# Second-half quotients on ScalarE and half of the second residual on GpSimd, in the middle and the tail of a two-layer transformer kernel

## The chip, the cores and the metric

The kernel runs on all 8 cores of one Trainium2 chip. Each core works on two of the sixteen sequences by itself; no data passes between the cores. The metric is the device time of the slowest core, in microseconds (us), as the median of several executions. A profile is one execution, shown for its slowest core (here core 5).

## The reference, cut to what matters

Each sequence has 1024 tokens of 256 channels. Two attentions, each followed by an int8-like feed-forward, are added to the stream:

```
x = x + attention_a(layernorm(x))
x = x + ffn(layernorm(x), rhs)
x = x + attention_b(layernorm(x))
x = x + ffn(layernorm(x), rhs)

def ffn(lhs, rhs):
    lhs_scale = max(max|lhs| over channels, 1e-12) / 127
    rhs_scale = the same over the rows of rhs
    q_lhs = clip(round(lhs / lhs_scale), -127, 127); q_rhs likewise
    return (q_lhs @ q_rhs) * lhs_scale * rhs_scale
```

What the change touches is the quotient `lhs / lhs_scale`, the rounding behind it, and the sum `x + ffn(...)`, the "second residual".

## The kernel before

A core goes through four stages, one after the other: `front_a` with `attend` "A" (the first attention), `middle_and_tail` as the middle ("M" ahead of its tiles' names), `attend` "C" (the second attention), and `middle_and_tail` again as the tail ("T"). The change lies in `middle_and_tail` alone (L1646). It is called with `following` for the middle, where the latents, rotations and split parts of the next attention are made as well, and without it for the tail, which only stores the result.

The stage handles the core's two sequences (items b = 0 and 1, "passes" below) in turn. The tokens of an item lie as 8 tiles of 128 tokens; a "half" is four of them (512 tokens, an area of 128x1024 elements). There is no planner: each engine has its list of calls written out by hand at the end of its block, and runs it in that order. Semaphores between the engines carry the dependences. One pass, by its functions:

- `spread` and `project` (TensorE, L2146 and L2155) and `scale_heads` (VectorE, L1884): the attention's heads are divided by their sums and projected. Both halves of the projection of item 1 are queued on TensorE behind the feed-forward of item 0.
- `first_residual` (VectorE, L1892 and L1895): projection plus input, half by half, with the statistics of the norm. `add_bias` (GpSimd, L222) has added the projection's bias to the input before.
- `deviation` (ScalarE, L2010), `normalise` (VectorE, L1873, first half) and `normalise_last` (ScalarE, L2016, second half): the norm, into `h`.
- `quotients` (VectorE): for each half the largest magnitude (L1905), the scale (L1908), its inverse (L1911), and the quotients `y = h * inv + ROUND` in four instructions, one for each token tile (L1914). ROUND is 1.5 times 2 to the 23rd, so that the f32 sum is rounded to a whole number. Semaphore `s_scale` counts the first three steps of both halves, `s_q` the quotients.
- `rounded` (ScalarE, L2026): takes ROUND off again and writes bf16, one instruction for a half, when `s_q` says that the half is there.
- `turn_operand` (TensorE, L2123): eight transposes for each half, first half 0, then half 1; only then `ffn` (L2131), eight matmuls for each half.
- `clamp_operand` (VectorE, L1922): copies a turned half out of PSUM, clamped to 127.
- `second_residual` (VectorE): eight scalings out of PSUM (L1929), four for each half, then two sums `xo = f + x1` (L1936), one for each half. The sums count in `s_x2`.
- SyncE stores each half of `xo` when its sum is done (L1791 to L1793).

In the middle, `second_norm` then takes the statistics of `xo` (L1855), and the norm, the transposes (`turn_h2`, L2167), the latents, the rotations (`rotate`, L1944 and L1948) and the split into three bf16 parts follow; GpSimd makes the third part (`low_parts`, L1838). VectorE's list puts `rotate(0, 0)` and `left_over(0, 0)` between the clamps and the second residual of item 1. GpSimd's list in the middle is the two memsets of the values, the four `add_bias`, then the `low_parts`; in the tail it has the one memset (L1829) alone. ScalarE's list in the middle has `copy_latents(0)` and `copy_v(0)` between the norm and the rounding of item 1.

The last lines of the functions that the change edits, as they are before:

```
for t in halves[half]:                                                      # quotients, L1913
    i = v.tensor_scalar(y[:, t, :], h[:, t, :], inv[:, t:t + 1], ROUND, ALU.mult, ALU.add)
i.then_inc(s_q, 1)
...
act.wait_ge(s_q, 2 * n + half + 1)                                          # rounded, L2025
act.activation(yb[:, tokens], y[:, tokens], ACT.Identity, bias=unround[:, 0:1]).then_inc(s_yb, 1)
```

Of the kernel before, what the change touches and what calls it, by code (L numbers as in the profile page):

```python
# [13 lines left out]
ALU = mybir.AluOpType  # L14
# [7 lines left out]
P = 128  # L22
# [1623 lines left out]
def middle_and_tail(nc, tag, a, ident, identb, eps, qw, rs, xin, residual, o, inverse, turn, xout, following, B, shared, rest_of,  # L1646
# [4 lines left out]
    with ExitStack() as ctx:  # L1651
# [7 lines left out]
        wo, wo_in = shared.wo, shared.wo_in  # L1659
        iselb, oT, inv_sums = shared.iselb, shared.item, shared.inv_sums  # L1660
        unround = sb("unround", [P, 1], F32)
        x, s_xb = residual.x, residual.biased
        x1 = sb("x1", [P, NT, E], F32)
        h = sb("h", [P, NT, E], F32)
# [68 lines left out]
        s_yT = sem("rounded_copied")  # L1733
        s_f = sem("ffn_mm")
        s_fs = sem("ffn_scaled")
        s_x2 = sem("second_residual")
        s_store = sem("x_stored")
        if following:
            n_weights = 11
# [39 lines left out]
        with nc.Block() as block:  # L1779
            @block.sync  # L1780
            def _(sp):
# [6 lines left out]

                def store(b):
                    for half in range(2):  # L1790
                        sp.wait_ge(s_x2, 2 * b + half + 1)  # L1791
                        tokens = slice(half * NT // 2, (half + 1) * NT // 2)
                        sp.dma_start(xout[b, half * BANK:(half + 1) * BANK].rearrange("(t p) c -> p t c", p=P),  # L1793
                                     xo[:, tokens]).then_inc(s_store, 16)
# [32 lines left out]
            @block.gpsimd  # L1827
            def _(pool):
                pool.memset(unround[:], -ROUND).then_inc(pre, 1)  # L1829
                if following:  # L1830
                    pool.memset(vt[:], 0.0).then_inc(s_blank, 1)
                    pool.wait_ge(s_blank, 1)
                    pool.memset(vt[:, :, :, :, D:D + 1], 1.0).then_inc(pre, 1)
                def low_parts(b):
                    for j in range(3):
                        rows = P if j < 2 else KVH * D
                        pool.wait_ge(s_mid, 3 * b + j + 1)
                        pool.tensor_tensor(parts[0:rows, j, 2], rest[0:rows, j], parts[0:rows, j, 1],  # L1838
                                           ALU.subtract).then_inc(s_cut, 1)

                if following:
                    for b in range(B):
                        for half in range(2):
                            residual.add_bias(pool, shared, turn, b, half)
                    for b in range(B):
                        low_parts(b)

            @block.vector
            def _(v):

                def statistics(src, w, turn, s_src, ready, s_one, s_two):
                    for half in range(2):
                        v.wait_ge(s_src, ready + half - 1)
                        for t in halves[half]:
                            i = v.bn_stats(st[:, w, t, :], src[:, t, :])  # L1855
                    i.then_inc(s_one, 1)
                    aggregate(w, turn, s_one, s_two)
# [42 lines left out]
                def quotients(n):  # L1900
                    wait_past(v, s_yb, 2 * n)
                    for half in range(2):
# [7 lines left out]
                        v.wait_ge(s_scale, 6 * n + 3 * half + 2)  # L1910
                        v.reciprocal(inv[:, tokens], scale[:, tokens]).then_inc(s_scale, 1)  # L1911
                        v.wait_ge(s_scale, 6 * n + 3 * half + 3)
                        for t in halves[half]:  # L1913
                            i = v.tensor_scalar(y[:, t, :], h[:, t, :], inv[:, t:t + 1], ROUND, ALU.mult, ALU.add)  # L1914
                        i.then_inc(s_q, 1)


                def clamp_operand(b, half):
# [6 lines left out]
                def second_residual(b):  # L1925
                    for half in range(2):
                        v.wait_ge(s_f, 2 * b + half + 1)
                        for t in halves[half]:
                            i = v.scalar_tensor_tensor(out=f[:, t, :], in0=ffn_out(b)[:, (t + NT // 2) % NT, :],  # L1929
                                                       scalar=scale[:, t:t + 1], in1=rs[:], op0=ALU.mult, op1=ALU.mult)  # L1930
                        i.then_inc(s_fs, 1)
                    wait_past(v, s_store, 32 * b)
                    for half in range(2):
                        wait_past(v, s_fs, 2 * b + half + 1)
                        tokens = slice(half * NT // 2, (half + 1) * NT // 2)
                        v.tensor_tensor(xo[:, tokens], f[:, tokens], x1[:, tokens], ALU.add).then_inc(s_x2, 1)  # L1936


                def rotate(b, j):
# [22 lines left out]
                    quotients(n)  # L1962

                def second_norm(b):
                    statistics(xo, 1, b, s_x2, 2 * (b + 1), s_stats2, s_aggr2)

                    wait_past(v, s_tr, KE * b)
                    normalise(h2, xo, 1, b, s_sd2, s_rstd2, s_shift2, s_norm2)
# [10 lines left out]
                second_residual(0)  # L1979
                if following:  # L1980
                    second_norm(0)
                v.wait_ge(s_x2, 2)
                first_residual(1)
                quantised(1)
                clamp_operand(1, 0)
# [20 lines left out]
            def _(act):  # L2006
# [14 lines left out]
                def rounded(n):  # L2021
                    wait_past(act, s_tb, 2 * n)
                    for half in range(2):
                        tokens = slice(half * NT // 2, (half + 1) * NT // 2)
                        act.wait_ge(s_q, 2 * n + half + 1)  # L2025
                        act.activation(yb[:, tokens], y[:, tokens], ACT.Identity, bias=unround[:, 0:1]).then_inc(s_yb, 1)  # L2026

# [34 lines left out]
                if following:  # L2062
# [8 lines left out]
                        act.dma_start(wkv[way * KVL:(way + 1) * KVL], a["wkv3"][:, way, :]).then_inc(w_in, 16)  # L2071
                    act.dma_start(rope[:], a["rope"]).then_inc(w_in, 16)
                    residual.load(act, xin, 1)
                act.wait_ge(pre, 2 if following else 1)

                act.activation(first_root[:], eps[:, 0:1], ACT.Sqrt).then_inc(s_table, 1)
                deviation(0, 0, s_aggr, s_sd)
# [240 lines left out]
```

## Time and profile before

| | us |
|---|---|
| median of 3 runs | 1049.42 (1049.07 to 1051.21) |
| the profiled execution, its own time | 1047.16 |
| its span (first to last instruction of core 5) | 1045.4 |
| spans of the 8 cores | 1037.0 to 1045.4 |
| VectorE busy, of the span | 754.0 (72%) |
| ScalarE busy | 638.9 (61%) |
| GpSimd busy | 419.3 (40%) |
| TensorE busy | 882.1 (84%) |

The busy times are those of the whole span and don't tell what bounds the stage of the change. On core 5 the middle lies between 577 and 703 us of the span and the tail between 985 and its end at 1045.4. In the rows below, times are us from the start of the span. A row of a timeline has the start, the length of the group in us, the engine (PE is TensorE, DVE is VectorE, ACT is ScalarE, POOL is GpSimd), the line, the operation, the tile written and the tiles read, the shapes and the count; in square brackets is the idle time of the engine before it and what ended it. Groups of one line that follow each other directly are merged, and may overlap the next by a little, since instructions of an engine overlap at their ends.

### The profile page before, as it was taken

How to read it: one execution, taken by the hardware profiler on the slowest of the kernel's cores; microseconds unless marked ns; L12 is line 12 of the kernel's file. 1: busy time of each engine (PE TensorE's matmuls, PEld its weight loads, DVE VectorE, ACT ScalarE, POOL GpSimd, SP SyncE). 2: the span in 40 equal slices, each digit the busy share in tenths (PEclk: the TensorE clock that was granted, in tenths of full speed). 3: DMA queues.
4: the chain of work that ended last, by engine and by line, in shares of the span. 5: the costliest groups of instructions: out<-in, count | busy, mean ns of one | idle time of the engine just before them, and what ended most of it. 6: DMA issues, size and time to landing. Idle time of an engine off the chain costs nothing. (4 is left out here: it accounts for less than half of the span.)

```text
span 1045.4 us, 19912 instructions; the slowest of 8 cores (1037.0 to 1045.4 us)
## 1 busy us (share of the span) xinstructions
PE 882.1 (84%) x7356; PEld 381.0 (36%) x7356; DVE 754.0 (72%) x1661; ACT 638.9 (61%) x815; POOL 419.3 (40%) x460
## 2 busy tenths in 40 slices
PE   3874879999999999999988476647999999999862
PEld 1552323343333333333322253322344444443341
DVE  3745858787887878787854796669777887783187
ACT  1345648888888888888977123420566566666511
POOL 5235437676766766675566400120011112222100
PEclk9987969999999999999999768656899999998976
DMA  6499872394757273542140610154231433302021
GB/s 156 33 230 224 134 127 50 83 126 104 104 112 95 50 109 59 101 72 54 33 106 3 191 41 0 61 117 100 34 53 44 110 51 51 52 14 59 13 74 51
DMA packets 69285, 85.71 MB, mean 82 GB/s; under 512 B 22771, under 2 KB 42147, under 8 KB 68964
## 3 DMA queue, kind: packets, MB, share of 16 engines
q1 hardware_dynamic: 64516, 80.24, 39.9%
q10 hardware_dynamic: 4176, 3.94, 1.3%
q8 instruction: 58, 0.95, 0.5%
q14 instruction: 39, 0.32, 0.1%
q0 software_dynamic: 496, 0.26, 0.1%
HBM read 61.62 MB, written 21.77 MB: 80 GB/s over the span
## 5 line engine op out<-in xcount | busy, mean ns | idle before, releaser
L1244 POOL TENSOR_TENSOR Anear<-Agates,tabs 128x484 f32<-128x484 f32 (+2 forms) x256 | 240.7, 941 | 153.6 <-DVE Asc L1407 150.0
L1303 ACT ACTIVATE Aprob<-Asc 128x1024 f32<-128x1024 f32 x256 | 261.2, 1021 | 12.5 <-DVE Asc L1407 11.2
L1407 DVE TENSOR_TENSOR Asc<-Asc,Anear 128x484 f32<-128x484 f32 (+2 forms) x256 | 155.8, 609 | 84.0 <-PE Asc L1476 80.7
L1337 DVE TENSOR_REDUCE Cmx<-Cmp 128x1 f32<-128x512 f32 (+3 forms) x276 | 173.9, 659 | 47.3 <-PE Cmp L1559 31.0
L1303 ACT ACTIVATE Cprob<-Csc 128x1024 f32<-128x1024 f32 (+4 forms) x176 | 150.3, 872 | 86.0 <-PE Csc L1468 85.7
L1280 ACT ACTIVATE Aabove<-Amp 128x512 f32<-128x512 f32 x232 | 138.9, 599 | 68.6 <-PE Amp L1510 64.6
L1333 DVE CUSTOM_DVE_ANT_0 Aabove<-Amp,Aabove 128x512 f32<-128x512 f32 x232 | 159.6, 688 | 19.1 <-PE Amp L1527 17.5
L1596 PE MATMUL Aop<-Aprob,values 128*17 128x256 f32 x2048 | 159.7, 385 | 6.6 <-ACT Aprob L1303 6.1
L1216 POOL TENSOR_SCALAR_AFFINE_SELECT Cprob<-Cprob 128x512 f32<-128x512 f32 x64 | 40.6, 634 | 230.8 <-ACT Cprob L1303 230.7
L1486 PE MATMUL Amp<-tabsb,item 128*128 128x242 bf16 (+2 forms) x464 | 102.5, 264 | 19.0 <-POOL item L1224 14.0
L1476 PE MATMUL Asc<-AQA,AKA 99*128 99x512 bf16 (+9 forms) x440 | 97.4, 325 | 1.8 <-ACT Aprob L1303 1.5
L1596 PE MATMUL Cop<-Cprob,next_v 128*17 128x128 f32 (+1 forms) x1728 | 93.7, 315 | 1.3 <-POOL Cprob L1216 1.1
L1556 PE MATMUL Cmp<-CKA,CQA 99*128 99x512 bf16 (+3 forms) x240 | 77.1, 346 | 1.9 <-DVE Cmx L1337 1.3
L1224 POOL TENSOR_TENSOR item<-ident,gall 128x512 bf16<-128x512 f32 x64 | 66.0, 1040 | 18.3 <-DVE Amx L1333 14.0
L1486 PEld LDWEIGHTS Amp<-tabsb,item 128*128 128x128 bf16 x464 | 43.6, 98 | 58.2 <-DVE Amx L1333 31.1
L1527 PE MATMUL Amp<-AKA,AQA 64*128 64x512 bf16 x160 | 64.7, 404 | 0.0
L1510 PE MATMUL Amp<-ADA,AQA 57*128 57x512 bf16 x160 | 63.6, 397 | 0.0
L1468 PE MATMUL Csc<-CQA,CKA 99*128 99x512 bf16 (+3 forms) x240 | 59.1, 336 | 4.7 <-ACT Cprob L1303 3.7
L1476 PE MATMUL Asc<-first_queries,first_keys 99*128 99x512 bf16 (+9 forms) x264 | 59.3, 329 | 0.0
L1596 PEld LDWEIGHTS Aop<-Aprob,values 128*17 128x17 f32 x2048 | 34.2, 95 | 68.9 <-ACT Aprob L1303 54.3
L1476 PEld LDWEIGHTS Asc<-AQA,AKA 99*128 99x128 bf16 (+1 forms) x440 | 28.6, 98 | 77.8 <-issue 56.4
L1596 PEld LDWEIGHTS Cop<-Cprob,next_v 128*17 128x17 f32 x1728 | 35.0, 96 | 54.9 <-issue 31.3
(254 smaller groups left out, 1244.0 us busy)
## 6 DMA issues: line engine op xcount, KB each, us to landing
Agates<-gate SPq DMA_DIRECT2D x16, 1024.0 KB, 7.5
AQA<-q SPq DMA_DIRECT2D x35, 128.0 KB
o<-group_out SPq DMA_DIRECT2D x64, 64.0 KB, 2.1
item<-o SPq DMA_DIRECT2D x4, 1024.0 KB, 5.7
tabs<-skew SPq DMA_DIRECT2D x32, 121.0 KB, 7.9
AKA<-k SPq DMA_DIRECT2D x30, 128.0 KB
CQA<-q SPq DMA_DIRECT2D x30, 128.0 KB
q<-parts SPq DMA_DIRECT2D x4, 768.0 KB, 10.6
```

The costliest lines, as they stand in the source:

```text
L1224: pool.tensor_tensor(DGB[:, t], ident[:].unsqueeze(1).to_broadcast([P, G, P]), gate, ALU.mult).then_inc(s_dgb, 1)
L1244: pool.tensor_tensor(near[:, u % 2, 0:hi - lo], gates[:, g, lo:hi], tabs[:, hg * G + g, place], ALU.mult).then_inc(s_prod, 1)
L1280: act.activation(above[:, u % 2], pair_banks(n, u)[1], ACT.Relu).then_inc(s_above, 1)
L1303: act.activation(prob[:, j % 2, heads[0]:heads[-1] + 1, lo:], score_view(u, heads, lo), ACT.Exp).then_inc(s_exp, 1)
L1333: vec.tensor_tensor_reduce(out=above[:, u % 2], in0=pair_banks(n, u)[0], in1=above[:, u % 2], scale=1.0, scalar=LOWEST, op0=ALU.add, op1=A ...
L1337: vec.reduce_max(mx[:, n % 2, lo // BANK, heads[0]:heads[-1] + 1, i], max_bank(n, u)[:, 0:len(heads) * (hi - lo)].rearrange("p (g c) -> p ...
L1407: vec.tensor_tensor(sc[:, u % 2, lo:hi], sc[:, u % 2, lo:hi], near[:, u % 2, 0:hi - lo], ALU.add).then_inc(s_near, 1)
L1476: i = pe.matmul(sc[:, u % 2, c0:c1], KA[at][0:rows, g, keys], QA[at][0:rows, g, c0:c1], start=opens, stop=True, skip_group_check=True)
L1486: pe.matmul(bank[:, c0 // 2:c1 // 2], DGB[:, i, g, :], tabsb[:, head, at + odd:at + c1 - c0:2], start=True, stop=True, skip_group_check=True)
L1527: pe.matmul(even, QA[at][0:EVEN_ROWS, g, i * P:(i + 1) * P], KA[at][0:EVEN_ROWS, g, 0::2], start=False, stop=True, skip_group_check=True). ...
L1556: x = pe.matmul(bank[:, base + lo:base + hi], QA[at][0:K0, g, i * P:(i + 1) * P], KA[at][0:K0, 0, lo:hi], start=(g == heads[0]), stop=True ...
L1596: x = pe.matmul(op[VW * g:VW * g + VS, c0:c1], values[:, b, j, head, :], prob[:, j % 2, g, c0:c1], start=(j == 0 and c0 in begins), stop=( ...
```

## The change

On the VectorE side, `quotients` makes only the first half's quotients; the second half's are made by ScalarE inside `rounded`, as four activations `y = Identity(inv * h + ROUND)` with the scale and a new constant tile `roundup` as pointer operands, before the second half's rounding. ScalarE waits for the sixth count of `s_scale` (the inverse of half 1) in place of VectorE's quotients, and then for its own `s_q`.

`second_residual` on VectorE makes the eight scalings and then the sum of the second half alone. A new function `first_sum` on GpSimd makes the sum of the first half, when the first four scalings are done (`s_fs` at 2b + 1) and the item before is stored. In GpSimd's list the two `first_sum` come behind `add_bias` and ahead of all `low_parts`. The count `s_x2` is split into one for each half, and those who waited for it (SyncE's store, the statistics, VectorE ahead of `first_residual(1)`) wait for each half's own.

The same code makes the middle and the tail, so every edit is there in four passes.

```diff
--- before.py
+++ after.py
@@ -1659,6 +1659,7 @@
         wo, wo_in = shared.wo, shared.wo_in
         iselb, oT, inv_sums = shared.iselb, shared.item, shared.inv_sums
         unround = sb("unround", [P, 1], F32)
+        roundup = sb("roundup", [P, 1], F32)
         x, s_xb = residual.x, residual.biased
         x1 = sb("x1", [P, NT, E], F32)
         h = sb("h", [P, NT, E], F32)
@@ -1733,7 +1734,7 @@
         s_yT = sem("rounded_copied")
         s_f = sem("ffn_mm")
         s_fs = sem("ffn_scaled")
-        s_x2 = sem("second_residual")
+        s_x2 = [sem(f"second_residual{half}") for half in range(2)]
         s_store = sem("x_stored")
         if following:
             n_weights = 11
@@ -1788,7 +1789,7 @@
 
                 def store(b):
                     for half in range(2):
-                        sp.wait_ge(s_x2, 2 * b + half + 1)
+                        sp.wait_ge(s_x2[half], b + 1)
                         tokens = slice(half * NT // 2, (half + 1) * NT // 2)
                         sp.dma_start(xout[b, half * BANK:(half + 1) * BANK].rearrange("(t p) c -> p t c", p=P),
                                      xo[:, tokens]).then_inc(s_store, 16)
@@ -1827,10 +1828,16 @@
             @block.gpsimd
             def _(pool):
                 pool.memset(unround[:], -ROUND).then_inc(pre, 1)
+                pool.memset(roundup[:], ROUND).then_inc(pre, 1)
                 if following:
                     pool.memset(vt[:], 0.0).then_inc(s_blank, 1)
                     pool.wait_ge(s_blank, 1)
                     pool.memset(vt[:, :, :, :, D:D + 1], 1.0).then_inc(pre, 1)
+                def first_sum(b):
+                    wait_past(pool, s_store, 32 * b)
+                    pool.wait_ge(s_fs, 2 * b + 1)
+                    pool.tensor_tensor(xo[:, 0:NT // 2], f[:, 0:NT // 2], x1[:, 0:NT // 2], ALU.add).then_inc(s_x2[0], 1)
+
                 def low_parts(b):
                     for j in range(3):
                         rows = P if j < 2 else KVH * D
@@ -1842,6 +1849,9 @@
                     for b in range(B):
                         for half in range(2):
                             residual.add_bias(pool, shared, turn, b, half)
+                for b in range(B):
+                    first_sum(b)
+                if following:
                     for b in range(B):
                         low_parts(b)
 
@@ -1850,7 +1860,7 @@
 
                 def statistics(src, w, turn, s_src, ready, s_one, s_two):
                     for half in range(2):
-                        v.wait_ge(s_src, ready + half - 1)
+                        v.wait_ge(s_src[half], ready)
                         for t in halves[half]:
                             i = v.bn_stats(st[:, w, t, :], src[:, t, :])
                     i.then_inc(s_one, 1)
@@ -1910,9 +1920,10 @@
                         v.wait_ge(s_scale, 6 * n + 3 * half + 2)
                         v.reciprocal(inv[:, tokens], scale[:, tokens]).then_inc(s_scale, 1)
                         v.wait_ge(s_scale, 6 * n + 3 * half + 3)
-                        for t in halves[half]:
-                            i = v.tensor_scalar(y[:, t, :], h[:, t, :], inv[:, t:t + 1], ROUND, ALU.mult, ALU.add)
-                        i.then_inc(s_q, 1)
+                        if half == 0:
+                            for t in halves[half]:
+                                i = v.tensor_scalar(y[:, t, :], h[:, t, :], inv[:, t:t + 1], ROUND, ALU.mult, ALU.add)
+                            i.then_inc(s_q, 1)
 
 
                 def clamp_operand(b, half):
@@ -1930,10 +1941,8 @@
                                                        scalar=scale[:, t:t + 1], in1=rs[:], op0=ALU.mult, op1=ALU.mult)
                         i.then_inc(s_fs, 1)
                     wait_past(v, s_store, 32 * b)
-                    for half in range(2):
-                        wait_past(v, s_fs, 2 * b + half + 1)
-                        tokens = slice(half * NT // 2, (half + 1) * NT // 2)
-                        v.tensor_tensor(xo[:, tokens], f[:, tokens], x1[:, tokens], ALU.add).then_inc(s_x2, 1)
+                    v.wait_ge(s_fs, 2 * b + 2)
+                    v.tensor_tensor(xo[:, NT // 2:], f[:, NT // 2:], x1[:, NT // 2:], ALU.add).then_inc(s_x2[1], 1)
 
 
                 def rotate(b, j):
@@ -1962,7 +1971,7 @@
                     quotients(n)
 
                 def second_norm(b):
-                    statistics(xo, 1, b, s_x2, 2 * (b + 1), s_stats2, s_aggr2)
+                    statistics(xo, 1, b, s_x2, b + 1, s_stats2, s_aggr2)
 
                     wait_past(v, s_tr, KE * b)
                     normalise(h2, xo, 1, b, s_sd2, s_rstd2, s_shift2, s_norm2)
@@ -1979,7 +1988,8 @@
                 second_residual(0)
                 if following:
                     second_norm(0)
-                v.wait_ge(s_x2, 2)
+                v.wait_ge(s_x2[0], 1)
+                v.wait_ge(s_x2[1], 1)
                 first_residual(1)
                 quantised(1)
                 clamp_operand(1, 0)
@@ -2022,6 +2032,12 @@
                     wait_past(act, s_tb, 2 * n)
                     for half in range(2):
                         tokens = slice(half * NT // 2, (half + 1) * NT // 2)
+                        if half == 1:
+                            act.wait_ge(s_scale, 6 * (n + 1))
+                            for t in halves[1]:
+                                i = act.activation(y[:, t, :], h[:, t, :], ACT.Identity, bias=roundup[:, 0:1],
+                                                   scale=inv[:, t:t + 1])
+                            i.then_inc(s_q, 1)
                         act.wait_ge(s_q, 2 * n + half + 1)
                         act.activation(yb[:, tokens], y[:, tokens], ACT.Identity, bias=unround[:, 0:1]).then_inc(s_yb, 1)
 
@@ -2071,7 +2087,7 @@
                         act.dma_start(wkv[way * KVL:(way + 1) * KVL], a["wkv3"][:, way, :]).then_inc(w_in, 16)
                     act.dma_start(rope[:], a["rope"]).then_inc(w_in, 16)
                     residual.load(act, xin, 1)
-                act.wait_ge(pre, 2 if following else 1)
+                act.wait_ge(pre, 3 if following else 2)
 
                 act.activation(first_root[:], eps[:, 0:1], ACT.Sqrt).then_inc(s_table, 1)
                 deviation(0, 0, s_aggr, s_sd)
```

## Rows read from the trace of the kernel before

**Rows 1.** Chain of waits, core 5, last pass: start us, us, engine, tile and line
```profile
...
1031.44 0.88 DVE Ty L1914 x3
...
1032.35 1.16 ACT Tyb L2026
...
1033.55 1.03 PE Tps L2123 x8
1034.59 3.43 PE Tps L2131 x16
...
1039.69 1.13 DVE Txo L1936
...
```

**Rows 2.** Timeline of the tail, core 5, all engines
```profile
...
984.90 0.10 POOL L1829 MEMSET Tunround<- 128x1 f32 x1 [1.83 <-POOLq L1088]
...
1006.65 1.14 DVE L1914 TENSOR_SCALAR Ty<-Th,Tinv 128x256 f32<-128x256 f32 x4
...
1007.83 1.15 ACT L2026 ACTIVATE Tyb<-Ty,Tunround 128x1024 bf16<-128x1024 f32 x1 [1.57 <-DVE Ty L1914]
...
1013.28 7.89 PE L2155 MATMUL Tps<-wo,item 128*128 128x256 f32 x32
...
1017.85 1.23 DVE L1892 TENSOR_TENSOR Tx<-Tps,residual 128x1024 f32<-128x1024 f32 x1 [0.40 <-PE Tps L2155]
...
1025.48 2.08 ACT L2016 ACTIVATE Th<-Tx,Tshift,Trstd 128x256 f32<-128x256 f32 x4 [0.53 <-DVE Tshift L1870]
...
1036.33 3.37 DVE L1929 SCALAR_TENSOR_TENSOR Tf<-Tps,Tscale,rs 128x256 f32<-128x256 f32 x8 [1.02 <-PE Tps L2131]
1039.61 2.35 DVE L1936 TENSOR_TENSOR Txo<-Tf,Tx 128x1024 f32<-128x1024 f32 x2
```

**Rows 3.** Timeline of the middle, core 5, VectorE: clamp, scalings and second residuals
```profile
...
607.85 0.69 DVE L1922 TENSOR_SCALAR MyT<-Mps 128x1024 bf16<-128x1024 bf16 x1 [0.59 <-PE Mps L2123]
...
609.59 3.34 DVE L1929 SCALAR_TENSOR_TENSOR Mf<-Mps,Mscale,rs 128x256 f32<-128x256 f32 x8
612.84 2.35 DVE L1936 TENSOR_TENSOR Mxo<-Mf,Mx 128x1024 f32<-128x1024 f32 x2
...
649.34 3.22 DVE L1929 SCALAR_TENSOR_TENSOR Mf<-Mps,Mscale,rs 128x256 f32<-128x256 f32 x8
652.48 2.45 DVE L1936 TENSOR_TENSOR Mxo<-Mf,Mx 128x1024 f32<-128x1024 f32 x2
...
```

**Rows 4.** Timeline of the middle, core 5, ScalarE and TensorE, second pass
```profile
...
638.06 2.18 ACT L2026 ACTIVATE Myb<-My,Munround 128x1024 bf16<-128x1024 f32 x2
...
640.94 1.89 PE L2123 MATMUL Mps<-identb,Myb 128*128 128x128 bf16 x16
...
661.35 3.65 PE L2167 MATMUL Mps<-ident,Mh 128*128 128x128 f32 x16 [13.40 <-ACT Mh L2016]
...
```

**Rows 5.** Timeline of the middle, core 5, GpSimd
```profile
...
584.66 4.65 POOL L222 TENSOR_TENSOR residual<-residual,bo 128x1024 f32<-128x1024 f32 x2 [6.55 <-DMA residual<-in_x]
...
650.59 2.13 POOL L1838 TENSOR_TENSOR next_parts<-Mrest,next_parts 128x1024 bf16<-128x1024 f32 x1 [51.75 <-ACT next_parts L2054]
...
691.54 4.20 POOL L1838 TENSOR_TENSOR next_parts<-Mrest,next_parts 128x1024 bf16<-128x1024 f32 x2 [13.27 <-ACT next_parts L2054]
...
```

**Rows 6.** Timeline of the middle, core 5, VectorE: instructions beside GpSimd, one alone
```profile
...
584.97 2.07 DVE L1042 CAST iparts<-iden 128x32 bf16<-128x32 f32 x1
...
645.85 1.23 DVE L1948 TENSOR_TENSOR Mrot<-Mrot 128x1024 f32<-128x1024 f32 x1
...
693.87 2.94 DVE L1948 TENSOR_TENSOR Mrot<-Mrot 64x1024 f32<-64x1024 f32 x1
...
```

**Rows 7.** Windows of cores 5 and 1 (PE busy, granted clock, DMA); core 1's projection
```profile
core 5: us, PE busy (x), PEclk, DMA share, GB/s
1008.00:1021.00 13.00, 11.96 (x56) 0.73 0.23 82
...
core 1: us, PE busy (x), PEclk, DMA share, GB/s
1008.00:1021.00 13.00, 11.23 (x56) 0.80 0.23 82
...
1013.20 7.07 PE L2155 MATMUL Tps<-wo,item 128*128 128x256 f32 x32
...
```

## The prediction

> **What bounds the kernel now.** I read the chain of waits of the slowest core first, because the edit touches two short serial stages and only what lies on their path can count. In the last pass of the tail the chain goes from hand to hand [rows 1]: VectorE's second-half quotients, ScalarE's rounding, TensorE's eight transposes, its sixteen feed-forward matmuls, and at the end VectorE's sums. The reader should see that no step waits for anything but the step before it. Nothing else hides in this pass.
>
> Then the timeline of the tail, all engines [rows 2], for the lengths and for who is idle. In the first pass TensorE sets the pace: it goes from the feed-forward straight into the next item's projection (7.89 us), and VectorE stands idle 0.40 us in front of the first residual that needs it. So in that pass what delays TensorE counts in full, and what shortens VectorE's second residual counts for nothing. In the second pass nothing follows, and both count.
>
> Third, VectorE in the middle [rows 3]. In its first pass VectorE waits 0.59 us for the turned second half, then runs without a gap through the scaling and the second residual into the norm, so there both the delay and the saving count. In the second pass ScalarE and TensorE come into it [rows 4]: ScalarE makes both roundings together (638.06 to 640.24), TensorE comes to its sixteen transposes at 640.94, and the second norm is followed by a TensorE that has stood idle 13.40 us for ScalarE's half of it. So what is left of the shift at the end of the second residual reaches the end of the middle. Last, GpSimd in the middle [rows 5] and the VectorE instructions that ran beside it [rows 6], for what the two do to one another.
>
> **Edit 1: second-half quotients to ScalarE.** Removed from VectorE: four scalings, 1.14 us [rows 2], in each of four passes (two in the middle, two in the tail). Added to ScalarE: four activations of the same shape (128x256, scale and bias by pointer) as its half of the norm, four in 2.08 us [rows 2]. They start from the same inverse scale as VectorE's did, at 1006.65 in the first pass of the tail, and ScalarE is free by then: it idles from 1006.26 to 1007.83 (1.57 us) before that rounding [rows 2]. The rounding then waits for quotients of its own engine instead of VectorE's; that hand-over was 0.04 us (1006.65 + 1.14 to 1007.83) and I take the same. So the second half is rounded 2.08 - 1.14 = 0.94, say 0.93 us later. TensorE's second eight transposes and both halves of the feed-forward are queued behind that, since TensorE turns both halves before it multiplies. This costs 0.93 us in the first pass of the middle, and in both of the tail. VectorE's free 1.14 us buys nothing: its next instruction, the clamp of half 0, has little to wait for, and the clamp of half 1 comes with the transposes.
>
> In the second pass of the middle there is slack. Before, half 1 of the transposes starts at about 640.94 + 1.89 / 2 = 641.88, though ScalarE was done at 640.24 [rows 4]. After, ScalarE takes from 638.06 one rounding (1.15), the quotients (2.08), the second rounding (1.15) and two hand-overs of 0.04, the last of them to TensorE: 642.52. So half 1 starts 0.64 us later than before, on top of what the first pass has left over. The bounds are 0 (TensorE's factors still cover it) and 0.93. Behind these activations ScalarE's next duty waits for the rotation's sum, which ends at 647.08 [rows 6]: hidden.
>
> Edit 1 together: 3 x 0.93 + 0.64 = **+3.43 us** on the path.
>
> **Edit 2: first half of the second residual to GpSimd.** Two VectorE sums take 2.35 us now, so one is worth 1.14 [rows 2]. GpSimd starts when the first four scalings are done (call this t0) and works beside the other four. t0 is half-way through the eight scalings: 1036.33 + 3.37 / 2 = 1038.0 in the last pass, 611.26 and 650.95 in the middle. VectorE's pair ends now at t0 + 3.96 (1041.96), t0 + 3.93 and t0 + 3.98 [rows 2, 3].
>
> No row has GpSimd adding two dense f32 tiles of 128x1024. The bounds are its 128x1024 subtraction, 2.13 us, and its bias sum, 4.65 / 2 = 2.33 us [rows 5]. I take 2.12, since that operation also has two dense inputs, where the bias is spread over the tokens. The Trainium skill, GPSIMD Engine Reference, section Performance versus the Vector engine, gives 4497 ns for a sum of 2048 columns; half of that, 2.25 us, is an estimate between the two, and the sum of all would be 0.4 us higher.
>
> The scalings read PSUM, and eight of them took 3.22 us with a GpSimd subtraction in their middle against 3.34 without [rows 3, 5]: they don't mind GpSimd. VectorE's second sum reads two tiles of SBUF, and such an instruction does mind. The rotation's sum takes 1.23 us alone; the one that began at 693.87, while GpSimd was at work from 691.54 to 695.74, took 2.94 [rows 5, 6]. So it stood still till 693.87 + 2.94 - 1.23 = 695.58, which is 0.16 before the end that the trace gives GpSimd. Before this change the second residual itself shows a sliver: 2.45 instead of 2.35 where a GpSimd subtraction ended 0.24 us into it [rows 3, 5].
>
> So: GpSimd runs from t0 + 0.07 (twice the least hand-over above, an estimate) to t0 + 2.19; VectorE is through with its scalings at about t0 + 1.67 but gets on only at t0 + 2.03, and ends at t0 + 3.24. That is some 0.71 us earlier than now, not 1.14. At GpSimd's 2.33 it is 0.50; without any standing still it is 1.14. The edit pays in three passes (both of the middle, the last of the tail) and not in the first of the tail: 3 x 0.71 = **-2.13 us**, between -1.5 and -3.4.
>
> The Trainium skill, SBUF — State Buffer, section Who interferes with whom, speaks against this edit: of a VectorE instruction with two SBUF inputs and a GpSimd instruction that reads SBUF, the second to issue is blocked until the first has finished. By that rule VectorE would go on at t0 + 2.19, not 2.03, the gain would be 0.55 each time, and the whole sum 0.5 us higher; the trace agrees that it blocks, but has the release 0.16 us sooner.
>
> **What costs nothing.** The constant's memset is one more like that at 984.90, 0.10 us at the start of the stage; ScalarE uses it 20 us later, at 1006.65 [rows 2]. GpSimd's wait for the store of the item before: that store follows its own second residual, and the passes lie 24 us apart in the tail (roundings at 1007.83 and 1032.35 [rows 1, 2]) and 40 in the middle (scalings at 609.59 and 649.34). SyncE takes half 0 from one semaphore and half 1 from the other, in the same order. Behind the new sum of the second item GpSimd has the low parts: the first of them, now at 650.59, comes some 4 us later; its store is the first of three that the early load waits for, and the other two parts come behind the second norm, whose transposes begin at 661.35 [rows 4].
>
> **Sum.** Middle: 0.93 + 0.64 - 2 x 0.71 = +0.15. Tail: 2 x 0.93 - 0.71 = +1.15. Together **+1.3 us**. The profiled execution took 1047.16 us (span 1045.4, 1.8 around it) and would take 1048.5; it stands 2.26 under the median of the runs, which goes from 1049.42 to 1050.7. A measurement of this kernel can tell about 0.2%, 2.1 us, from no change, so the forecast is a small loss that hardly shows: it stays same up to 1051.5. With GpSimd at 2.33 the sum is 1.3 + 0.6 = 1.9, 1051.3.
>
> **Rivals.** *VectorE doesn't stand still*: the gain is 1.14 three times, the sum 3.43 - 3.42 = 0, 1049.4. For it: nothing but that these two tiles were never seen together; against it rows 6. *GpSimd takes two turns*: in the second pass of the middle the first low part waits right behind the new sum. If it goes before VectorE's waiting sum, VectorE stands still for a further 2.13 us and the time is 1.3 + 2.1 = +3.4, 1052.8, slower. It decides as soon as GpSimd's queue wins at the point where one instruction ends and the next begins. Against it: a VectorE cast that began at 584.97, inside a pair of GpSimd sums lasting from 584.66 to 589.31, was done at 587.04, so it got in between the two [rows 5, 6]. For it: that cast was tiny. *The clock of TensorE falls otherwise*: the projection in the tail took 7.89 us on the slowest core and 7.07 on core 1, with 0.73 and 0.80 of 2.4 GHz granted over the same stretch [rows 2, 7], so that both rose from the level of 1.2 to that of 2.4 within it, behind the same transposes and feed-forward. A shift of 0.9 us may move the rise to either side: 0.8 us in the tail and as much in the middle, -1.6 or +1.6 around the forecast, 1049.1 or 1052.3; faster by 2 us needs more than that. *It doesn't do what it says* is no rival: both pieces of work move by name.
>
> **How the numbers follow.** Forecast as told (GpSimd between 2.12 and 2.33): 0.60, of which 0.08 comes out slower by the spread of runs (1049.07 to 1051.21 before). No standing still: 0.10, same. Two turns: 0.14, slower but for 0.01. Clock for it: 0.07, half of it faster by over 0.2%. Clock against it: 0.09, 0.07 slower. So faster 0.04, same 0.68, slower 0.28. The range goes from 1049.0 (a little under no standing still) to 1053.2 (a little over two turns).
>
> **What would show it.** In the changed profile: four ScalarE quotients of 2.1 us between inverse and rounding; the second eight transposes 0.9 us later in both passes of the tail; a GpSimd sum of about 2.1 us from the middle of the scalings; VectorE's one sum of the second residual showing some 1.6 us instead of 1.2, the rest being the standing still; the tail 1.1 us longer and the middle about as long as now. It is wrong if that sum shows 1.2 us, if it shows over 3 us in the second pass of the middle, or if the middle and tail don't account for the difference.

## The result and the profile after

The changed kernel took 1053.45 us in the median of 6 runs, the kernel before 1049.34 beside it: ratio 1.0036, 95% interval [1.0021, 1.0050], so 2.2 to 5.2 us slower. One run of each kernel (1102.31 and 1099.75 us) fell in a slower state; such runs count in these two medians, but not in the ratios and spans given here and below. The forecast was a loss of 1.3 us. The profiled execution took 1052.52 us with a span of 1050.5 on core 0. VectorE's busy time went from 754.0 to 747.5 us, ScalarE's rose from 638.9 to 646.5 and GpSimd's from 419.3 to 430.5: the work moved as the edit says, and the time got longer.

The chain of waits of the slowest core, in the same last pass as [rows 1] (start, us, engine, tile and line; the changed file's lines lie 9 to 16 further down):

```profile
1033.68 0.19 DVE Tinv L1921
...
1033.90 2.08 ACT Ty L2038 x4
...
1036.00 1.16 ACT Tyb L2042
...
1037.20 1.03 PE Tps L2139 x8
1038.24 1.72 PE Tps L2147 x8
...
1039.98 3.24 DVE Tf L1940 x8
...
1043.32 1.90 DVE Txo L1945
```

The reader should see two things. ScalarE's quotients (2.08 us) now stand on the path between the inverse and the rounding. And the one sum that VectorE has kept shows 1.90 us, where its two sums took 2.35 together before [rows 2], 1.21 each with a little overlap.

The timeline of the tail on core 0, all engines, beside [rows 2]:

```profile
1008.69 0.18 DVE L1921 RECIPROCAL Tinv<-Tscale 128x4 f32<-128x4 f32 x1
1008.90 2.07 ACT L2038 ACTIVATE Ty<-Th,Troundup,Tinv 128x256 f32<-128x256 f32 x4 [0.40 <-DVE Tinv L1921]
...
1011.01 1.15 ACT L2042 ACTIVATE Tyb<-Ty,Tunround 128x1024 bf16<-128x1024 f32 x1
1012.21 1.03 PE L2139 MATMUL Tps<-identb,Tyb 128*128 128x128 bf16 x8 [2.62 <-ACT Tyb L2042]
...
1020.57 1.23 DVE L1902 TENSOR_TENSOR Tx<-Tps,residual 128x1024 f32<-128x1024 f32 x1 [0.38 <-PE Tps L2171]
...
1039.98 3.23 DVE L1940 SCALAR_TENSOR_TENSOR Tf<-Tps,Tscale,rs 128x256 f32<-128x256 f32 x8 [1.02 <-PE Tps L2147]
1041.79 2.34 POOL L1839 TENSOR_TENSOR Txo<-Tf,Tx 128x1024 f32<-128x1024 f32 x1 [22.68 <-DVE Tf L1940]
1043.32 1.90 DVE L1945 TENSOR_TENSOR Txo<-Tf,Tx 128x1024 f32<-128x1024 f32 x1
```

From the end of the inverse to the second transposes it is now 1012.21 - 1008.87 = 3.34 us; on core 5 before it was 1009.03 - 1006.62 = 2.41. In the first pass of the tail VectorE still idles 0.38 us for TensorE, as it idled 0.40 [rows 2], so what it saved there counted for nothing. In the last pass GpSimd works from 1041.79 to 1044.13. VectorE's sum could have begun at 1043.32, and 1043.32 + 1.90 - 1.22 = 1044.00 is when it did: it stood still for 0.68 us, until 0.13 before GpSimd's end.

In the middle on core 0, GpSimd's list, beside [rows 5]:

```profile
615.16 2.35 POOL L1839 TENSOR_TENSOR Mxo<-Mf,Mx 128x1024 f32<-128x1024 f32 x1 [13.40 <-DVE Mf L1940]
653.78 2.35 POOL L1839 TENSOR_TENSOR Mxo<-Mf,Mx 128x1024 f32<-128x1024 f32 x1 [36.28 <-DVE Mf L1940]
656.09 3.11 POOL L1845 TENSOR_TENSOR next_parts<-Mrest,next_parts 128x1024 bf16<-128x1024 f32 x1
671.70 2.12 POOL L1845 TENSOR_TENSOR next_parts<-Mrest,next_parts 128x1024 bf16<-128x1024 f32 x1 [12.50 <-ACT next_parts L2070]
```

and VectorE's at the second of these:

```profile
651.99 3.22 DVE L1940 SCALAR_TENSOR_TENSOR Mf<-Mps,Mscale,rs 128x256 f32<-128x256 f32 x8
655.31 1.90 DVE L1945 TENSOR_TENSOR Mxo<-Mf,Mx 128x1024 f32<-128x1024 f32 x1
657.14 2.70 DVE L1865 BATCH_NORM_STATS2 Mst<-Mxo 128x6 f32<-128x256 f32 x8
```

GpSimd's sum takes 2.35 us each time, not 2.12. The low part right behind it shows 3.11 instead of 2.12: it stood still for 1 us while VectorE's waiting sum went first. So VectorE got in between two GpSimd instructions, as the cast of [rows 6] had.

ScalarE and TensorE in that pass, beside [rows 4]; first ScalarE, then TensorE:

```profile
640.30 1.14 ACT L2042 ACTIVATE Myb<-My,Munround 128x1024 bf16<-128x1024 f32 x1
641.34 2.06 ACT L2038 ACTIVATE My<-Mh,Mroundup,Minv 128x256 f32<-128x256 f32 x4
643.43 1.15 ACT L2042 ACTIVATE Myb<-My,Munround 128x1024 bf16<-128x1024 f32 x1
```

```profile
643.16 1.04 PE L2139 MATMUL Mps<-identb,Myb 128*128 128x128 bf16 x8
644.64 0.83 PE L2139 MATMUL Mps<-identb,Myb 128*128 128x128 bf16 x8 [0.44 <-ACT Myb L2042]
```

The sixteen transposes that ran in one piece before are parted: TensorE waits for ScalarE in front of the last eight.

### The profile page after: what moved, and what is told of

It reads as the page before. It is cut to its first block and busy times, and to the rows that moved or that the text cites. A ratio compares the mean times of both kernels' runs of the same rounds, so it can differ in the third digit from the quotient of the medians.

```text
span 1050.5 us, 19920 instructions; the slowest of 8 cores (1040.9 to 1050.5 us)
## 1 busy us (share of the span) xinstructions
PE 881.6 (84%) x7356; PEld 380.5 (36%) x7356; DVE 747.5 (71%) x1641; ACT 646.5 (62%) x831; POOL 430.5 (41%) x466
```

## The experiments

The time of the slowest core spreads by several us between executions of one kernel, about as much as the effects. So I read each kernel in two more ways. **Hand-overs**: the time between two instructions of the path, in the mean of the 8 cores of a profile; they repeat to some 0.05 us where no TensorE work of changing length lies between. **Spans**: the mean of all cores' spans over the executions compared, with its standard error. "Middle" is from its first matmul to the first matmul of the second attention, "tail" from its first matmul to the end of its last sum; means of 8 cores, and of all profiles of the kernel. Behind the last sum the span goes on with the stores; that piece is not in the tail, but in the last row of the second table.

| kernel | profiles | middle | tail | together |
|---|---|---|---|---|
| before | 4 | 123.51 | 57.14 | 180.65 |
| changed | 4 | 124.60 | 58.63 | 183.22 |
| edit 1 alone | 1 | 123.92 | 59.42 | 183.34 |
| edit 2 alone | 1 | 123.11 | 56.92 | 180.03 |
| edit 2, scalings in PSUM | 2 | 122.97 | 56.24 | 179.21 |
| both, scalings in PSUM | 1 | 123.75 | 58.04 | 181.79 |
| both, GpSimd's sum flat | 1 | 124.60 | 58.56 | 183.16 |

The hand-overs, in us ("statistics" are those of the second norm):

| | before | changed | edit 1 | edit 2 | edit 2, PSUM |
|---|---|---|---|---|---|
| inverse to scalings, middle, first pass | 5.40 | 6.33 | 6.34 | 5.40 | 5.40 |
| value copy to rotation, middle, second pass | 5.45 | 6.25 | 6.35 | 5.90 | 6.09 |
| inverse to scalings, tail, second pass | 5.37 | 6.30 | 6.31 | 5.37 | 5.37 |
| scalings to statistics, middle, first pass | 5.47 | 5.09 | 5.43 | 5.10 | 4.47 |
| rotation to statistics, middle, second pass | 11.38 | 11.02 | 11.39 | 11.02 | 10.34 |
| scalings to end, tail, second pass | 5.60 | 5.24 | 5.58 | 5.23 | 4.65 |
| statistics to end of the middle | 47.88 | 48.09 | 46.28 | 48.05 | 49.09 |
| last sum of the tail to end of the span | 3.47 | 3.95 | 3.77 | 3.58 | 4.45 |

Two rows need care. The second, "value copy to rotation", is a mean of two cases that TensorE's clock parts; the section on the prediction takes it apart. Edit 2 doesn't touch that stretch; its 5.90 and 6.09 are above the 5.45 since the clock was up there on one core of 8 and one of 16, against 13 of 32.

In the last row it is the first half's sum that counts. The span ends 4.59 us (median over the cores) after the end of that sum in the kernel before and 4.60 in both kernels with edit 2 and without edit 1, though the other half's sum ends 1.1 us after the first's with the tile in SBUF and 0.4 to 0.55 us after it in the PSUM kernel. In all kernels with edit 1 it is 4.90 or 4.91: the transfers take 3.2 to 3.3 us there on most cores, in place of 2.9 to 3.0; why was not tried. Here are the stores on SyncE's queue, the first of which starts with the first half's sum, for the kernel before (core 5, span 1045.4), the PSUM kernel (core 2, span 1044.3) and the changed kernel (core 4, span 1042.1):

```profile
1040.85 1.51 SPq L1793 DMA_DIRECT2D out_dram<-Txo  x2
```

```profile
1039.77 0.93 SPq L1793 DMA_DIRECT2D out_dram<-Txo  x2
```

```profile
1037.22 1.45 SPq L1794 DMA_DIRECT2D out_dram<-Txo  x2
```

**Edit 1 alone.** ScalarE's quotients, both sums on VectorE:

```diff
+                        if half == 1:
+                            act.wait_ge(s_scale, 6 * (n + 1))
+                            for t in halves[1]:
+                                i = act.activation(y[:, t, :], h[:, t, :], ACT.Identity, bias=roundup[:, 0:1],
+                                                   scale=inv[:, t:t + 1])
+                            i.then_inc(s_q, 1)
```

> Edit 1 alone: ScalarE makes the second-half quotients, VectorE makes both sums of the second residual as before. Theory 1 (the two edits add up on the path): ScalarE's four quotients of 2.07 us stand where VectorE's took 1.14, so 0.93 us three times and some 0.6 to 0.9 in the second pass of the middle: the middle +1.6 us, the tail +1.9, together +3.4, a ratio of about 1.0033. Rival (the loss of the whole change lies outside the two stages, in the attentions): the middle and the tail take less than 1 us more and the rest of the span is longer by 2 or more.

Ratio 1.0023 [0.9996, 1.0050]; spans 1046.45 ± 0.44 against 1042.79 ± 0.22, +3.7 us. The hand-overs are the expected ones: +0.94 in the first pass of the middle, +0.90 in the second (a mean of two cases, as said), +0.94 in the last of the tail; the tail is 2.3 longer in all, 0.4 more than its two hand-overs. The middle in this profile is only 0.4 longer, because its end was 1.6 us shorter: there TensorE had the higher clock (below). The rival is out: the loss is in the two stages.

**Edit 2 alone.** GpSimd's sum, all quotients on VectorE:

```diff
+                def first_sum(b):
+                    wait_past(pool, s_store, 32 * b)
+                    pool.wait_ge(s_fs, 2 * b + 1)
+                    pool.tensor_tensor(xo[:, 0:NT // 2], f[:, 0:NT // 2], x1[:, 0:NT // 2], ALU.add).then_inc(s_x2[0], 1)
```

> Edit 2 alone: GpSimd makes the first half of the second residual, VectorE makes all quotients as before. Theory 1: with GpSimd's sum at 2.35 us, as the changed kernel's profile shows, VectorE's own sum stands still some 0.6 us and a pass gains 0.5 us, three times (not in the first pass of the tail): the middle -1.0, the tail -0.5, together -1.5 us, ratio about 0.9986. Rival (GpSimd's sum is no gain at all: the hand-over and the standing still eat it): 0 within 0.3 us.

Ratio 0.9965 [0.9934, 0.9995]; spans 1041.00 ± 0.22 against 1042.79 ± 0.22, -1.8 us. The three hand-overs behind the scalings are 0.37, 0.36 and 0.37 shorter, 1.1 together. This half of the change alone beats both kernels. The rival is out. The 0.5 for a pass that was expected came out as 0.37, and only some 0.26 of the tail's reaches the end of the span (5.60 + 3.47 before, 5.23 + 3.58 here).

**Edit 2 with the second-half scalings in PSUM**, so that VectorE's sum reads one tile of SBUF and one of PSUM:

```diff
-                            i = v.scalar_tensor_tensor(out=f[:, t, :], in0=ffn_out(b)[:, (t + NT // 2) % NT, :],
+                            at = (t + NT // 2) % NT
+                            i = v.scalar_tensor_tensor(out=f[:, t, :] if half == 0 else ffn_out(b)[:, at, :], in0=ffn_out(b)[:, at, :],
...
-                    v.tensor_tensor(xo[:, NT // 2:], f[:, NT // 2:], x1[:, NT // 2:], ALU.add).then_inc(s_x2[1], 1)
+                    v.tensor_tensor(xo[:, NT // 2:], ffn_out(b)[:, 0:NT // 2], x1[:, NT // 2:], ALU.add).then_inc(s_x2[1], 1)
```

> Edit 2 alone, with VectorE's second-half scalings written back to PSUM in place of the SBUF tile f, so that VectorE's sum has one SBUF input (x1) and one from PSUM. Theory 1 (VectorE stands still because both engines read two tiles of SBUF at once): the sum takes 1.2 us again and begins when the scalings end; a pass gains 1.1 us three times: the middle -2.3, the tail -1.1, together -3.4 us, ratio about 0.9967. Rival (the 1.8 to 1.9 us of VectorE's sum have another cause, such as a late hand-over or GpSimd's writes into the same tile): the same as edit 2 with f in SBUF, about -1.5 us, and the sum still shows 1.8.

VectorE in the last pass of the tail, core 2, then GpSimd:

```profile
1035.59 1.66 DVE L1938 SCALAR_TENSOR_TENSOR Tf<-Tps,Tscale,rs 128x256 f32<-128x256 f32 x4 [1.01 <-PE Tps L2139]
1037.30 1.67 DVE L1938 SCALAR_TENSOR_TENSOR Tps<-Tps,Tscale,rs 128x256 f32<-128x256 f32 x4
1039.07 1.23 DVE L1943 TENSOR_TENSOR Txo<-Tps,Tx 128x1024 f32<-128x1024 f32 x1
```

```profile
1037.40 2.34 POOL L1837 TENSOR_TENSOR Txo<-Tf,Tx 128x1024 f32<-128x1024 f32 x1 [21.31 <-DVE Tf L1938]
```

VectorE's sum takes 1.23 us and begins at 1039.07, while GpSimd is at work until 1039.74. So the standing still is gone, with GpSimd's sum as long as ever, and the low part behind it takes 2.12 to 2.13 us on every core in place of 3.10: two tiles of SBUF on both sides are what held it. The hand-overs are 1.0, 1.04 and 0.95 us shorter, nearly the 1.1 that was expected. Yet the ratio was 0.9996 [0.9961, 1.0031], spans -1.9 ± 0.6: not the 3.4 that was expected, so I ran it again:

> Edit 2 alone with the second-half scalings in PSUM, once more, since its first comparison with the kernel before was too wide to tell. Theory 1, from the hand-overs: three passes 0.97 us shorter, -2.9 us, ratio about 0.9972. Rival (what the hand-overs gain is lost elsewhere): 1.000.

0.9991 [0.9968, 1.0014], spans -1.6 ± 0.5. So the rival holds in part. About 1.2 us of what the hand-overs gain is lost at the end of the middle (49.09 instead of 47.88), where TensorE's clock fell (below). And the tail's 0.95 is mostly lost behind the last sum: the first half's sum, from which the stores go out, is no earlier than in edit 2 alone, and the span goes on for 4.16 us in the median in place of 3.46. So in time the PSUM form gained nothing over edit 2 alone (spans -1.9 and -1.6 against -1.8).

**Both edits, with the scalings in PSUM:**

> Both edits, with the second-half scalings written back to PSUM. Theory 1: edit 1's +3.4 us and the full gain of -3.4 cancel: 0 within 0.5 us of the kernel before, some 1.9 us less than the changed kernel. Rival (the second-half sum is not what holds): as the changed kernel, +2 to +4 us.

Ratio 1.0021 [0.9985, 1.0057], spans +1.6 ± 0.5: 1.8 us less than the changed kernel's, as expected, but not down to the kernel before. 1.0 of the 1.6 lies behind the last sum (4.47 us in place of 3.47).

**GpSimd's sum over flat tiles**, in the changed kernel (`xo`, `f` and `x1` each as 1024 columns instead of 4 x 256):

> The changed kernel with GpSimd's sum written over flat tiles of 1024 columns in place of four tiles of 256. Theory 1 (the four rows of the access cost the 0.23 us that the sum took more than the low parts' subtraction): the sum takes 2.12 us, VectorE's sum 1.65, and three passes gain 0.23 us each, 0.7 us less than the changed kernel. Rival (f32 against bf16 operands is what costs): 2.35 us again, nothing gained.

On its slowest core, GpSimd in the middle:

```profile
614.66 2.36 POOL L1839 TENSOR_TENSOR Mxo<-Mf,Mx 128x1024 f32<-128x1024 f32 x1 [13.39 <-DVE Mf L1941]
654.10 2.34 POOL L1839 TENSOR_TENSOR Mxo<-Mf,Mx 128x1024 f32<-128x1024 f32 x1 [37.09 <-DVE Mf L1941]
656.41 3.10 POOL L1846 TENSOR_TENSOR next_parts<-Mrest,next_parts 128x1024 bf16<-128x1024 f32 x1
```

2.35 us again, ratio 1.0044 [1.0027, 1.0060]: the access is not what costs. Whether it is the operands' type stays open. A subtraction of f32 tiles of 128x512 in the first stage took 1.06 us, twice which is 2.11.

**The two kernels once more**, to part the change from an execution:

> The changed kernel once more, unaltered, to part what belongs to it from what belongs to an execution. Theory 1: the two stages hold the whole difference, +2.3 us by the hand-overs measured so far (middle +0.8, tail +1.5), ratio about 1.0022; the first attention's part (up to the middle's first matmul), 1.5 us longer in the first profile, goes back to within the spread of the other kernels, 575.8 to 576.7 us in the mean of the cores. Rival: the attention is really longer in this program, 577 us or more again, and the ratio is 1.0036 or above.

> The kernel before, unaltered, for a second profile of it. Theory 1: the first attention's part in the mean of the cores lies at 575.8 to 577.4 us, anywhere in the spread that the other kernels show; the tail again 57.0 to 57.7 us on a core, the middle 121 to 126. Rival: it is 575.8 again to 0.3 us, and the 577.4 of the changed kernel is the program's own.

> The changed kernel once more, unaltered, for its stages alone. In three profiles so far the mean of its cores is 182.6 to 183.3 us for middle and tail together, 2.2 more than the kernel before, while the spans of all executions stand 3.4 apart. Theory 1 (the difference lies in the two stages, and the rest is the spread of executions): middle and tail 182.5 to 183.5 again, attentions within a us of the kernel before. Rival (TensorE's clock falls worse behind the change): the first or the second attention, or the TensorE-paced end of the middle, longer by over 1 us than in the kernel before.

> The kernel before, unaltered, for its stages. Theory 1: middle and tail together 180.5 to 181.5 us in the mean of the cores, the first attention's part 575.5 to 577.5, the second's 281.3 to 282. Rival: one of the attentions shorter than in the changed kernel by over 1 us.

> As the third profile of the changed kernel: theory 1 182.5 to 183.5 us for middle and tail together; rival: an attention or the end of the middle longer by over 1 us.

> As the third profile of the kernel before: theory 1 180.5 to 181.5 us for middle and tail together; rival: an attention shorter than in the changed kernel by over 1 us.

The second comparison gave 1.0043 [1.0028, 1.0059], not the 1.0022 that was expected. The first attention's part, 577.4 us in the first profile after against 575.9 before, was 575.3, 576.8 and 575.9 in the next three of the changed kernel, and 576.9, 576.3 and 578.1 in those of the kernel before: chance. The second attention took 281.8 after and 281.4 before in the mean of four each. Middle and tail together lie 2.6 us apart; single profiles spread more than expected (180.1 to 181.1 before, 182.6 to 184.0 after). The rivals, an attention or an end of the middle longer by over 1 us, are out (-0.5, +0.4 and +0.2 in the means).

## Why the prediction came out as it did

**Edit 1, right in three passes, and in the fourth by luck.** Three passes at +0.93 were forecast, and +0.93 or +0.94 measured, since the 2.08 us of the norm's activations [rows 2] were the 2.07 of the quotients. For the second pass of the middle 0.64 was forecast, between 0 and 0.93, and 0.80 measured (5.45 to 6.25, where the kernel before itself varies from 4.69 to 5.78 between profiles). That mean is made of two cases. TensorE on core 3, before and after, from the factors on:

```profile
638.73 1.99 PE L2201 MATMUL Mps<-Mlatq,Mwqb 64*128 64x512 f32 x8 [0.78 <-ACT next_v L2059]
640.65 1.07 PE L2123 MATMUL Mps<-identb,Myb 128*128 128x128 bf16 x16
```

```profile
635.83 1.99 PE L2217 MATMUL Mps<-Mlatq,Mwqb 64*128 64x512 f32 x8 [0.78 <-ACT next_v L2075]
637.75 0.62 PE L2139 MATMUL Mps<-identb,Myb 128*128 128x128 bf16 x8
639.93 0.62 PE L2139 MATMUL Mps<-identb,Myb 128*128 128x128 bf16 x8 [1.56 <-ACT Myb L2042]
```

On core 3 the granted clock stayed at 2.4 GHz from the factors to the feed-forward; on core 5 before, where the transposes took 1.89 us [rows 4], it was 0.73 of that in the mean. Where it stayed up (13 of 32 cores before, 13 of 32 after), there is no slack: TensorE waits 1.56 us for ScalarE, and the stretch goes from 4.53 to 6.10 us, +1.57. Where it had fallen (the other 19 cores each time), it goes from 6.08 to 6.36, +0.28. So neither case shows 0.64, and the upper bound of 0.93 was wrong. It counted what VectorE saves, but in this pass VectorE's second-half quotients were done at 634.07 on core 5, four us before ScalarE came to its roundings (638.06 [rows 4]), so the quotients' full 2.1 us delay ScalarE's second rounding (its end, from the start of the value copy: 2.67 us before, 4.77 after, on every core). The sum, 3.4 forecast, is 3.6 by hand-overs and 3.7 ± 0.5 by the spans of edit 1 alone; that these two agree is partly chance, since in the profile of edit 1 alone the end of the middle gave 1.6 us back.

**Edit 2, the step that failed in size**: "That is some 0.71 us earlier than now, not 1.14". The mechanism was as told: VectorE's sum stands still until 0.13 us before GpSimd's end, it gets in ahead of the low part, and the first pass of the tail gives nothing. But a pass gained 0.37. Of the missing 0.34, 0.23 is GpSimd's length: between 2.12 and 2.33 I took the shorter, for having two dense inputs, and the longer was right (2.35): a sum of two dense tiles takes it too, so the bias's spread was no reason, nor, by the flat sum, are the four rows of the access. The rest is the hand-over to GpSimd, 0.08 to 0.15 and 0.12 in the mean instead of 0.07 (in the PSUM kernel, scalings done at 1035.59 + 1.66 = 1037.25, GpSimd's sum at 1037.40), the 0.03 by which the release came nearer to GpSimd's end, and 0.03 that is left over. The release read from one row, 0.16 before GpSimd's end, was nearly right: 0.12 to 0.13 on every core and in every pass where both sums read SBUF. By the rule of the Trainium skill, SBUF — State Buffer, section Who interferes with whom, blocked until the other has finished, a pass gains 0.55 with the short sum and would gain 0.32 with the long one. That 0.32 lies near the 0.37 by chance: the trace has the release sooner than the rule, and the late start of GpSimd makes up for it. With 3 x 0.37 in place of 3 x 0.71, the forecast's own sum is 3.43 - 1.11 = 2.3 us.

**The rest.** The hand-overs give 0.93 + 0.80 - 0.38 - 0.36 + 0.93 + 0.93 - 0.36 = 2.5 us (the tail's first pass went from 5.40 to 6.33 like the middle's), the stages 2.6 in four profiles each, the spans 3.4 ± 0.5 (1045.70 against 1042.35), and the ratios 3.8 and 4.5 us, with lower ends at 2.2 and 2.9. The stages end with the last sum; behind it the span goes on for 3.95 us instead of 3.47, which makes 3.0 of the 3.4. The 0.4 that is left lies within the errors of the spans, and neither attention holds it clearly in the profiles. So by the prediction's own test the middle and the tail account for the difference only with the stores counted in. It had put those at nothing ("SyncE takes half 0 from one semaphore and half 1 from the other, in the same order") and took the pass to end with VectorE's second sum. But from the scalings of the last pass to the end of the span it is 5.60 + 3.47 = 9.07 us before and 5.24 + 3.95 = 9.19 after: nothing of what edit 2 saved in that pass reached the end. The middle became 1.1 us longer, where it was to stay as it was, and the tail 1.5 instead of 1.1. The median, 1053.45, lies 0.25 above the range, whose upper end was meant for the two turns of GpSimd; that it came so near the range is luck.

**The rivals.** No standing still: refuted by 1.76 to 1.93 us in every profile with both sums in SBUF, and by 1.23 in PSUM. Two turns of GpSimd: refuted by the low part's 3.11 us. The clock: at work, but hardly in the changed kernel's own difference. Beside the transposes it was up on as many cores after as before, and the end of the middle is 0.2 us longer; it showed in two experiments.

## What to carry to other kernels

A piece of a serial chain is not made cheaper by giving it to an engine that is idle but slower: 2.07 us for 1.14 costs 0.93 whenever the next engine waits for it, and up to the whole 2.07 (1.57 here) where the old owner had made it ahead of time. Help from GpSimd beside VectorE is worth what is left after the two have taken turns at SBUF: look whether VectorE's own next instruction reads two SBUF tiles, and put one of them in PSUM if the path allows it. Then follow the path to the last instruction, stores included, before counting the gain: here the sum took some 0.6 us less for it, and no measurement shows the kernel faster than with edit 2 alone. Where a row of the trace bounds a cost from both sides, cost the edit at the end that hurts it before calling the sum the likeliest.

## What the runs showed that I had not expected

At the end of the middle TensorE's clock moves more time than the edits do. Windows of 30 us from just before the latents of the second pass; edit 1 alone (core 4), then the changed kernel (core 0):

```profile
664.00:694.00 30.00, 20.81 (x80) 0.84 0.40 85
```

```profile
663.00:693.00 30.00, 27.05 (x80) 0.67 0.36 77
```

The columns are the stretch, its length, TensorE's busy time and instructions, the granted clock, the share of the DMA engines and GB/s. In both stretches 80 matmuls are counted; they took TensorE 20.81 us at 0.84 of 2.4 GHz granted, and 27.05 at 0.67. With edit 1 alone the clock rose from 1.2 to 2.4 GHz earlier in that stretch and stayed up, on all eight cores of its one profile; the end of the middle was 1.6 us shorter for it. It is not the edits alone that decide this: in the kernel before it rose early on 15 of 32 cores, mostly in two of the four profiles, and in the changed kernel on none of 32. TensorE in edit 1 alone (core 4) and in the PSUM kernel (core 2):

```profile
667.35 2.63 PE L2214 MATMUL Mps<-Mlatkv,Mwkv 32*64 32x512 f32 x8
669.91 3.70 PE L2185 MATMUL Mps<-MhT,Mwlat 128*128 128x512 f32 x8
...
679.44 1.99 PE L2210 MATMUL Mps<-Mlatq,Mwqb 64*128 64x512 f32 x8 [2.39 <-ACT Mlatq L2046]
681.35 1.99 PE L2222 MATMUL Mps<-Mwkv,Mlatkv 32*128 32x64 f32 x16
684.12 1.99 PE L2210 MATMUL Mps<-Mlatq,Mwqb 64*128 64x512 f32 x8 [0.78 <-ACT next_v L2068]
```

```profile
661.91 1.93 PE L2213 MATMUL Mps<-Mlatkv,Mwkv 32*64 32x512 f32 x8
663.77 3.70 PE L2184 MATMUL Mps<-MhT,Mwlat 128*128 128x512 f32 x8
...
674.00 2.52 PE L2209 MATMUL Mps<-Mlatq,Mwqb 64*128 64x512 f32 x8 [3.10 <-ACT Mlatq L2045]
676.45 3.67 PE L2221 MATMUL Mps<-Mwkv,Mlatkv 32*128 32x64 f32 x16
680.90 3.79 PE L2209 MATMUL Mps<-Mlatq,Mwqb 64*128 64x512 f32 x8 [0.78 <-ACT next_v L2067]
```

The PSUM kernel comes to this stretch sooner and has the higher clock earlier still. It then idles 3.10 us for ScalarE, and the clock falls to 1.2 GHz in the matmuls behind: 3.67 for 1.99 and 3.79 for 1.99 us. On six of its eight cores, and on four of eight in its second profile, the factors and values ran slow like this, and that is where 1.2 us of its gain went. Why the clock rises early in one run and late in another is not shown, and what would hold it up there was not tried.
